# Decoder layer on one core: the first attention unit's load, maxima and the cross-attention's keys and values are put elsewhere, and loops are written out

## The chip, the cores and the metric

The kernel runs on one core of one Trainium2 chip. The metric is the time of one execution on the device in microseconds (us): three runs of the kernel before took 1026.79 to 1032.87 us, with a median of 1028.6 us. A profiled execution is a run of its own, and its time stands beside its span below.

## The reference

A pre-norm decoder layer on x (4 batches, 1024 tokens, 256 wide): blocked self-attention, cross-attention to 77 keys a batch, and a mixture of 8 experts (two of them for each token) with a shared expert. Cut to what matters here:

```python
x = x + attn(layernorm(x))        # 16 heads of 16, blocks of 64 tokens
x = x + xattn(layernorm(x), ctx)  # 77 keys a batch, one head of 256
x = x + ffn(layernorm(x))         # top 2 of 8 experts, and a shared one

# attn: q, k, v = h @ W.T + b. Blocks 0 and 15 see all keys; block i sees block 0,
# blocks i-1, i, i+1 and block 15 (the blocks beside the ends: 0, 1, 2, 15 and 0, 13, 14, 15)
scores = einsum('bhqd,bhkd->bhqk', qx, kx) * scale
ctx = einsum('bhqk,bhkd->bhqd', softmax(scores), vx)
# xattn: k = ctx @ Wk + bk, v = ctx @ Wv + bv, softmax((h @ Wq + bq) @ k.T) @ v
# ffn: y += c[:, e] * (silu(x @ W1 + B1) * (x @ W3 + B3)) @ W2 + B2, over the experts
```

## The kernel before, in words

Each engine runs its own instruction list in order; the lists meet at semaphores. Loads and stores are issued by SyncE (SP) in the order of its list, some small ones by POOL.

**Projections.** The tokens of a batch are taken in two halves of 512; there are eight halves (n = 2b + s). For each half VectorE forms the moments and the normalised rows (`moments`, `norm`), TensorE transposes them (`turn`, banks 6 and 7), ScalarE copies the transposed rows to SBUF (`copy_xT`), TensorE multiplies by the weights (`project`: Q and K in banks 0 to 3, L1210, then V in banks 4 and 5, L1216). ScalarE writes the f16 high part of Q and K (`keep_hi`, L1061), VectorE the rest that the high part leaves (`split`, `qk_lo`, L732) and V plus bias (L739). SyncE stores each half to DRAM (`store`, L563 and L567). `qk_hi`, `qk_lo` and `v_out` have two buffers: the half n waits for the store of half n - 2 (`qk_stored`, `v_stored`). A helper `halves` runs the turn of one half ahead of the projection of another, with a hardware loop over batches 0 to 2.

**The order on SyncE.** After the constants it stores batches 0 and 1, waits for them, loads the first two units (`load_unit`, L584 and L589: per unit 24 transfers to the stacks of K and Q and three of V), and only then stores batches 2 and 3.

**Units.** A unit is one batch and eight heads; there are eight units, each of 18 steps in two groups of 4 heads. In a step TensorE forms the scores of one key tile (`scores`), ScalarE takes their exponential (L1080), and TensorE multiplies by V (`values`, L1293). What is subtracted ahead of the exponential is a maximum of each row, formed in 72 *slots* a unit: TensorE forms scores into one of the two WORK banks (6 and 7, handed out in turn by `Ring`), VectorE takes the maximum (`max_slot`, L762). After a group's 36 slots, `negate`, a transposition on TensorE (`shift`), a copy on VectorE (`keep_shift`) and four small transfers issued by POOL (`shift_rows`, L419) put the maxima into the Q stack; the group's first scores wait for these (`m_in`). Within a unit each step has four slots: in steps 0 to 5 the unit's own last 24, from step 6 on the first 48 of the next unit. The last unit has no slots from step 6 on.

**Ahead of the first unit** stands `first`: its 48 slots by themselves, and between them on TensorE the cross-attention's keys and values (`keys_and_values`: L1330, L1335, L1345, L1351, in banks 0 to 5), which ScalarE and VectorE copy out (`KcT`, `G`, `g0`, `Vc` at L820). The first unit waits for those copies (`gv_kept`).

**Behind the units** come cross-attention and the third layer norm in eight steps, the choice of experts, the shared expert in 16 blocks and the experts in 40 blocks, whose rows POOL adds to the output with indirect transfers. `each_half` and `each_block` run the inner steps of these in hardware loops (three passes of two steps; one and four passes of eight blocks).

Of the kernel before, what the change touches and what calls it, by code (L numbers as in the profile page):

```python
# [39 lines left out]
BEFORE_TURN = 3  # L40
PAIRS = HH // 2
# [47 lines left out]
def ring_places():  # L89
# [5 lines left out]
    for R, (b, hf) in enumerate(units):  # L95
        for q in range(UNIT_STEPS):
# [10 lines left out]
            n += min(BEFORE_TURN, slots)  # L107
            for what in turned:
                places[what] = n
                n += 1  # L110
# [15 lines left out]
def program(nc, x, wq, wk, wv, bq, bk, bv, ctxT, xwqT, xwk, xwv, xbq, xbk, xbv, gateT, w_all, b1, b3, b2, out):  # L126
# [5 lines left out]
    with ExitStack() as ctx:  # L132
# [27 lines left out]
        with ExitStack() as early:  # L160
# [25 lines left out]
            xbv_all = oT[0:KEYS, 0, 0:DIM]  # L186
# [84 lines left out]
        kc_made, kc_kept, gv_made, gv_kept = sem("kc_made"), sem("kc_kept"), sem("gv_made"), sem("gv_kept")  # L271
# [27 lines left out]
        def halves(eng, before, after):  # L299

            before(0, 0)
            with eng.Fori(0, BATCH - 1) as b:
                before(b, 1)
                after(b, 0)
                before(b + 1, 0)
                after(b, 1)
            before(BATCH - 1, 1)
            after(BATCH - 1, 0)
            after(BATCH - 1, 1)

# [10 lines left out]
        def each_half(eng, step):  # L321

            step(0, 0)
            with eng.Fori(0, BATCH - 1) as b:
                step(b, 1, inner=True)
                step(b + 1, 0, inner=True)
            step(BATCH - 1, 1)
# [19 lines left out]
        def each_block(eng, step, count, lead=3):  # L347
# [3 lines left out]
            with eng.Fori(0, (count - BUFS) // BUFS) as quad:  # L351
                for k in range(lead, lead + BUFS):
                    step(Block(quad, 0) + k, None)
# [11 lines left out]
        def _(pool):  # L365
# [39 lines left out]
            with pool.Fori(0, BATCH) as b:  # L405
                rsqrt(b, 0)
                rsqrt(b, 1)
# [139 lines left out]
        def _(sp):  # L547
# [47 lines left out]
            sp.dma_start(xbv_all, xbv.partition_broadcast(KEYS)).then_inc(xw_in, 16)  # L595
# [8 lines left out]
            with sp.Fori(0, 2) as b:  # L604
                store(b, 0)
                store(b, 1)
            for s in range(2):
                sp.wait_ge(qk_stored[s], 64)
                sp.wait_ge(v_stored[s], 64)
            sp.wait_ge(consts, 16)  # L610
            sp.wait_ge(filled_in, 64)
            load_unit(0, 0, False)
            load_unit(0, 1, False)
            with sp.Fori(2, BATCH) as b:
                store(b, 0)
                store(b, 1)
# [3 lines left out]
            with sp.Fori(1, BATCH) as b:  # L620
# [25 lines left out]
            with sp.Fori(0, EXPERTS // 2 - 1) as half:  # L646
# [20 lines left out]
            with sp.Fori(1, SHARED_BLOCKS // BUFS) as quad:  # L667
# [15 lines left out]
            with sp.Fori(1, BLOCKS // BUFS) as quad:  # L683
# [6 lines left out]
        def _(dve):  # L690
# [31 lines left out]
            def split(b, s, ahead=None):  # L722
                n = 2 * b + s
                for i in range(4):
                    if ahead and i == 1:
                        moments(*ahead)
                    if ahead and i == 3:
                        norm(*ahead)
                    dve.wait_ge(hi_made, 4 * n + i + 1)
                    if i == 0:  # L730
                        dve.wait_ge(qk_stored[s], 32 * b)
                    nc.vector.scalar_tensor_tensor(out=qk_lo[s][:, i, :], in0=ps[:, i, :], scalar=qk_bias[:, i:i + 1],  # L732
                                                   in1=qk_hi[s][:, i, :], op0=ALU.add, op1=ALU.subtract).then_inc(qk_split, 1)
                for j in range(2):
                    dve.wait_ge(v_made[s], 2 * b + j + 1)
# [8 lines left out]

            for s in range(2):
                moments(0, s)
                norm(0, s)
            with dve.Fori(0, BATCH - 1) as b:
                for s in range(2):
                    split(b, s, ahead=(b + 1, s))  # L750
            for s in range(2):
                split(BATCH - 1, s)
# [55 lines left out]
            def first():  # L808
                for i in range(GROUP_SLOTS):
                    max_slot(i)  # L810
                negate(0, 0, 0)
                for i in range(GROUP_SLOTS, TURN_FIRST):
                    max_slot(i)
                keep_shift(0, 0, 0)
                for i in range(TURN_FIRST, FIRST_SLOTS):
                    max_slot(i)
                dve.wait_ge(xw_in, 128)
                dve.wait_ge(gv_made, 3)
                for b in range(BATCH):
                    last = nc.vector.tensor_tensor(Vc[0:KEYS, b, :], ps[0:KEYS, 4 + b // 2, 256 * (b % 2):256 * (b % 2) + 256], xbv_all, ALU.add)  # L820
                last.then_inc(gv_kept, 1)

            def unit(b, hf, ahead, prior):
                for q in range(UNIT_STEPS):
# [9 lines left out]
                    if q == SHIFT_AT[0] and ahead:  # L834
                        keep_shift(*ahead, 0)
                    for i in slots[BEFORE_TURN:]:
# [208 lines left out]
        def _(act):  # L1045
            act.wait_ge(w_in, 96)

            def copy_xT(b, s):
                n = 2 * b + s
                act.wait_ge(turned[s], b + 1)  # L1050
                act.wait_ge(v_made[s], 2 * b)
                for c in range(CHUNKS):
                    last = nc.scalar.copy(xnT[s][:, c, :], ps[:, 6 + c, :])
                last.then_inc(xT_copied, 1)

            def keep_hi(b, s):
                n = 2 * b + s
# [5 lines left out]

            halves(act, copy_xT, keep_hi)
# [24 lines left out]
            def first():  # L1089

                act.wait_ge(xw_in, 128)
                for m in range(CHUNKS):
                    act.wait_ge(kc_made, m + 1)
# [459 lines left out]
```

## Time and profile before

| | before |
|---|---|
| median of 3 runs | 1028.6 us |
| profiled execution, its own time | 1039.17 us |
| its span, first to last instruction | 1037.5 us |
| mean granted TensorE clock | 0.895 of 2.4 GHz |
| TensorE busy | 854.9 us (82%) |
| VectorE busy | 654.4 us (63%) |
| ScalarE busy | 452.0 us (44%) |
| POOL busy | 338.4 us (33%) |
| HBM over the span | 91 GB/s |

The page of the profile shows one execution. Its slices give the busy share of each engine over the span in tenths, its chain follows the work that ended last back to what released it, and its groups give the mean time of one instruction and what ended the idle time ahead of it. A TensorE that is busy may run at either of its two clock levels, 1.2 and 2.4 GHz: the granted clock, as a share of 2.4 GHz, tells which (0.50 is 1.2 GHz throughout).

### The profile page before, as it was taken

To read this page: it belongs to the slowest core of one execution; us is meant where nothing else is said; L and a number is where in the kernel's file an instruction comes from. 1 tells how busy PE (TensorE), PEld (TensorE's weight loads), DVE (VectorE), ACT (ScalarE), POOL (GpSimd) and SP (SyncE) were. 2 spreads that over 40 slices of the span, in tenths; PEclk is the share of its full clock that TensorE was granted. 3 is DMA by queue.
4 is the path that set the end of the run, shared out by engine and by line. 5 is a ranking of instruction groups with operands and counts; after the bars stand their busy time and mean duration, and the time that the engine had idled before them with its cause. 6 is when DMAs were issued, how large, how long until landed. Compare 5 with 4: busy or idle time off the path is not lost.

```text
span 1037.5 us, 29954 instructions
## 1 busy us (share of the span) xinstructions
PE 854.9 (82%) x11046; PEld 600.6 (58%) x11047; DVE 654.4 (63%) x1500; ACT 452.0 (44%) x787; POOL 338.4 (33%) x345
## 2 busy tenths in 40 slices
PE   2999578999898989898987687873599499999991
PEld 1565334555555555555554576763499378888881
DVE  5663477777777767776762477665666356666661
ACT  1331103555555545554555334432244145656551
POOL 5010000111111111111112245344377516777766
PEclk9999897999999999999998565655699799999997
DMA  5647800131313131313000992221443465667642
GB/s 161 209 141 178 260 1 3 34 78 35 78 35 77 34 77 35 77 34 76 4 4 17 303 293 89 81 73 49 168 153 107 140 196 96 101 117 118 115 80 26
DMA packets 107131, 102.54 MB, mean 99 GB/s; under 512 B 13939, under 2 KB 96576, under 8 KB 106896
## 3 DMA queue, kind: packets, MB, share of 16 engines
q1 hardware_dynamic: 90384, 83.65, 28.9%
q0 software_dynamic: 16640, 17.36, 9.4%
q8 instruction: 80, 1.31, 0.5%
q14 instruction: 27, 0.22, 0.1%
HBM read 46.93 MB, written 47.06 MB: 91 GB/s over the span
## 4 chain that ended last, share of the span: by engine, by line
PE 58%; DVE 19%; issue 8%; SPq 6%; DMA 5%; POOL 2%; ACT 1%; DVEq 0%; POOLq 0%; ACTq 0%
PE banks L1502 13%; DVE mx L762 11%; PE banks L1293 10%; PE banks L1515 6%; PE banks L1243 5%; PE banks L1210 4%; SPq L640 3%; PE banks L1244 2%; PE banks L1482 2%; PE banks L1239 2%; SPq L584 2%; PE banks L1266 2%; PE banks L1321 2%; PE banks L1216 2%; PE banks L1455 2%
## 5 line engine op out<-in xcount | busy, mean ns | idle before, releaser
L762 DVE TENSOR_REDUCE mx<-banks 128x1 f32<-128x320 f32 (+2 forms) x576 | 278.8, 523 | 99.7 <-PE banks L1244 65.2
L1080 ACT ACTIVATE probs<-banks 128x640 f32<-128x640 f32 (+1 forms) x288 | 208.5, 776 | 188.8 <-PE banks L1274 159.8
L1502 PE MATMUL banks<-xT,w_hi 128*128 128x256 f16 x896 | 160.8, 278 | 3.8 <-issue 1.8
L1293 PE MATMUL banks<-probs,v 128*32 128x128 f32 (+2 forms) x3840 | 131.6, 274 | 1.2 <-ACT probs L1080 0.5
L1502 PE MATMUL banks<-xT,w_lo 128*128 128x256 f16 x448 | 124.4, 278 | 0.0
L1293 PEld LDWEIGHTS banks<-probs,v 128*32 128x32 f32 x3840 | 90.7, 111 | 29.8 <-issue 6.4
L1502 PEld LDWEIGHTS banks<-xT,w_hi 128*128 (+1 forms) x896 | 89.1, 99 | 18.5 <-issue 5.7
L419 POOL DMA_DIRECT2D q_stack<-mT x64 | 32.0, 506 | 201.7 <-DVE mT L782 201.3
L1243 PE MATMUL banks<-k_stack,q_stack 128*64 128x128 f16 x768 | 87.5, 241 | 12.3 <-DVE mx L762 3.7
L426 POOL TENSOR_TENSOR x_rows<-x_rows,att 128x256 f32<-128x256 f32 x32 | 23.1, 722 | 223.0 <-DVE att L805 223.0
L1150 ACT CAST xT<-banks 128x512 f16<-128x512 f32 x56 | 32.8, 586 | 135.6 <-PE banks L1482 135.6
L1244 PE MATMUL banks<-k_stack,q_stack 128*64 128x192 f16 (+1 forms) x768 | 88.1, 249 | 0.0
L1515 PE MATMUL banks<-w_hi,xT 128*128 (+1 forms) x448 | 83.1, 273 | 4.0 <-ACT xT L1171 2.4
L1036 DVE TENSOR_TENSOR xT<-banks,xT 128x512 f16<-128x512 f32 x56 | 38.6, 691 | 71.1 <-ACT xT L1150 70.9
L1243 PEld LDWEIGHTS banks<-k_stack,q_stack 128*64 128x64 f16 x768 | 41.8, 108 | 65.5 <-DVE mx L762 44.4
L519 POOL DMA_INDIRECT slots<-rows,slot x64 | 63.9, 999 | 38.3 <-issue 38.3
L1002 DVE SCALAR_TENSOR_TENSOR xn<-banks,b_sb,xn 128x256 f32<-128x256 f32 x112 | 49.1, 479 | 28.3 <-PE banks L1502 13.5
L1515 PE MATMUL banks<-w_lo,xT 128*128 (+1 forms) x224 | 61.0, 272 | 0.0
L1268 PE MATMUL banks<-q_stack,k_stack 50*64 50x256 f16 x896 | 54.6, 288 | 5.3 <-issue 4.5
L1239 PE MATMUL banks<-k_stack,q_stack 128*64 128x512 f16 x256 | 47.0, 406 | 13.3 <-DVE mx L762 11.2
L1161 ACT ACTIVATE xn<-banks,b_sb 128x256 f32<-128x256 f32 x112 | 47.1, 472 | 14.4 <-PE banks L1502 9.5
L1515 PEld LDWEIGHTS banks<-w_hi,xT 128*128 128x128 f16 x448 | 43.6, 97 | 15.3 <-issue 8.5
(185 smaller groups left out, 1536.2 us busy)
## 6 DMA issues: line engine op xcount, KB each, us to landing
slots<-blank SPq DMA_DIRECT2D x10, 1060.0 KB, 15.8
w_raw<-in_w_all SPq DMA_DIRECT2D x9, 768.0 KB, 5.5
k_stack<-qk_parts SPq DMA_DIRECT2D x96, 64.0 KB, 2.2
q_stack<-qk_parts SPq DMA_DIRECT2D x96, 64.0 KB, 2.1
blk_rows<-slots SPq DMA_DIRECT2D x20, 265.0 KB, 3.1
w_raw<-slots SPq DMA_DIRECT2D x20, 265.0 KB, 3.3
v_rows<-v_out SPq DMA_DIRECT2D x16, 272.0 KB, 4.0
v<-v_rows SPq DMA_DIRECT2D x8, 544.0 KB, 4.3
```

The costliest lines, as they stand in the source:

```text
L519: pool.indirect_dma_start(out=slots, out_offset=bass.IndirectOffsetOnAxis(ap=slot[:, k, t:t + 1], axis=0), in_=rows[:, t, :], in_offset=No ...
L762: nc.vector.tensor_reduce(mx[:, pair, col:col + 1], WORK[r][:, 0:width], AX.X, ALU.max).then_inc(work_used[r], 1)
L1002: last = nc.vector.scalar_tensor_tensor(out=h_f[a.k % 2][:, m, :], in0=ps[:, 4 + a.k % 2, GROUP * m:GROUP * m + GROUP], scalar=b3_sb[:, e, ...
L1080: nc.scalar.activation(probs[q % 3][:, 2 * p:2 * p + 2, 0:width], ST[p][:, :, 0:width], ACT.Exp, scale=SCALE).then_inc(exped[p], 1)
L1161: last = nc.scalar.activation(sil[a.k % 2][:, m, :], ps[:, 2 + a.k % 2, GROUP * m:GROUP * m + GROUP], ACT.Silu, bias=b1_sb[:, e, m:m + 1], ...
L1239: last = nc.tensor.matmul(out_, queries, K[:, 512 * piece:512 * piece + 512], start=True, stop=True)
L1243: nc.tensor.matmul(out_[:, 0:P], queries, K[:, 0:P], start=True, stop=True)
L1244: last = nc.tensor.matmul(out_[:, P:P + band.stop - band.start], queries, K[:, band], start=True, stop=True)
L1268: last = nc.tensor.matmul(S[64 * half:64 * half + 64, 0:256].rearrange("p (a q) -> p a q", a=2), keys, Q.rearrange("p (a q) -> p a q", q=P ...
L1293: last = nc.tensor.matmul(PO[32 * k:32 * k + 32, bank, at:at + tokens.stop - tokens.start], V[hf][:, which, key_tile, h * VW:h * VW + 32], ...
L1502: last = nc.tensor.matmul(ps[:, base + r, GROUP * m:GROUP * m + GROUP], w[:, e, which, c, P * m:P * m + P], (x_lo if lo else x_hi)[r][:, c ...
L1515: last = nc.tensor.matmul(ps[:, 6 + r, DIM * t:DIM * t + DIM], (h_lo if lo else h_hi)[r][:, c, P * t:P * t + P], w[:, e, 2, c, :], start=( ...
```

## The change

- SyncE stores batch 0 only, loads the first unit (`load_first(0)`: whole stacks, 12 transfers of twice the size, and three of V), stores batch 1, loads the second unit, and stores batches 2 and 3.
- V comes ahead of Q and K in a half; the transposed rows of the next half go into V's banks 4 and 5, between the half's second and third product. Banks 6 and 7 are free for slots.
- The 48 slots of the first unit stand in pieces between the products of halves 3 to 7: 4, 11, 11, 10 and 12 of them. `negate` stands at the end of half 6, the transposition of its result in half 7 behind V.
- Cross keys and values are formed in the last unit, in seven pieces at steps 7 to 10 and 13 to 15, in the WORK banks; VectorE copies each out. `gv_kept` and its kin are gone. `xbv_all` gets a tile of its own.
- All hardware loops become straight code, on every engine.

The core of the diff (what is left out repeats one of these on another engine, or replaces a loop by straight code in the same way):

```diff
+CONTEXT_AT = (7, 8, 9, 10, 13, 14, 15)
+
+PIECES = ("v0", "v1", "qk0", "qk1", "turn", "qk2", "qk3")
+FIRST_IN_HALF = {3: (0, 0, 0, 0, 1, 1, 2), 4: (2, 2, 2, 1, 1, 2, 1), 5: (2, 2, 2, 1, 1, 2, 1), 6: (2, 2, 1, 1, 1, 2, 1), 7: (2, 2, 2, 2, 0, 2, 2)}
...
         def each_half(eng, step):
 
             step(0, 0)
-            with eng.Fori(0, BATCH - 1) as b:
+            for b in range(0, BATCH - 1):
                 step(b, 1, inner=True)
                 step(b + 1, 0, inner=True)
             step(BATCH - 1, 1)
...
-            with sp.Fori(0, 2) as b:
-                store(b, 0)
-                store(b, 1)
-            for s in range(2):
-                sp.wait_ge(qk_stored[s], 64)
-                sp.wait_ge(v_stored[s], 64)
+            store(0, 0)
+            store(0, 1)
             sp.wait_ge(consts, 16)
             sp.wait_ge(filled_in, 64)
-            load_unit(0, 0, False)
-            load_unit(0, 1, False)
-            with sp.Fori(2, BATCH) as b:
+            for s in range(2):
+                sp.wait_ge(qk_stored[s], 32)
+                sp.wait_ge(v_stored[s], 32)
+            load_first(0)
+            store(1, 0)
+            store(1, 1)
+            load_first(1)
+            for b in range(2, BATCH):
                 store(b, 0)
                 store(b, 1)
...
+            def split(n):
+                b, s = divmod(n, 2)
...
                 for j in range(2):
+                    slots(("v0", "v1")[j])
                     dve.wait_ge(v_made[s], 2 * b + j + 1)
...
+                    if j == 1 and n == 2 * BATCH - 1:
+                        keep_shift(0, 0, 0)
+                for i in range(4):
+                    slots(f"qk{i}")
+                    if i == 1 and n + 2 < 2 * BATCH:
+                        moments(b + 1, s)
+                    if i == 3 and n + 2 < 2 * BATCH:
+                        norm(b + 1, s)
+                    dve.wait_ge(hi_made, 4 * n + i + 1)
...
+                    if i == 1:
+                        slots("turn")
+                if n == 2 * BATCH - 2:
+                    negate(0, 0, 0)
...
+            def project(n):
...
+                        slots(("v0", "v1")[t // 2])
+                if n == 2 * BATCH - 1:
+                    shift(0, 0, 0)
+                for i in range(4):
+                    need(pe, qk_split, 4 * (n - 1) + i + 1)
...
+                    slots(f"qk{i}")
+                    if i == 1:
+                        if n + 1 < 2 * BATCH:
+                            turn(n + 1)
+                        slots("turn")
...
+            def context(k):
+
+                r, n = ring.next()
+                pe.wait_ge(work_used[r], n)
+                if k < 2:
                     for c in range(CHUNKS):
...
+                        last = nc.tensor.matmul(WORK[r][:, 0:BATCH * KEYS], xw[1][:, c, P * k:P * k + P], ctx_sb[:, c, :], start=(c == 0), stop=(c == 1))
...
             def first():
...
+                turn(0)
+                for n in range(2 * BATCH):
+                    project(n)
+                pe.wait_ge(qk_split, 8 * BATCH)
+                pe.wait_ge(v_kept, 4 * BATCH)
...
+                    if not ahead and q in CONTEXT_AT:
+                        if q == CONTEXT_AT[0]:
+                            pe.wait_ge(xw_in, 128)
+                        context(CONTEXT_AT.index(q))
                     more(MAX_SLOTS)
```

## Rows read from the trace of the kernel before

**Rows 1.** The page's chain that ended last, shares of the span by engine

```profile
PE 58%; DVE 19%; issue 8%; SPq 6%; DMA 5%; POOL 2%; ACT 1%; DVEq 0%; POOLq 0%; ACTq 0%
```

**Rows 2.** Stretches: length, busy PE, PEld, DVE, ACT, POOL, clock, DMA share, GB/s

```profile
57.86:69.06 11.20, 11.20 (x43) 6.91 (x42) 7.32 (x21) 3.82 (x6) 1.27 (x2) 1.00 0.46 149
126.00:160.60 34.60, 24.95 (x193) 11.40 (x193) 25.62 (x58) 2.06 (x5) 2.31 (x4) 0.92 0.11 36
521.10:566.00 44.90, 37.82 (x870) 23.61 (x869) 18.43 (x50) 28.54 (x39) 5.51 (x9) 0.92 0.01 3
```

**Rows 3.** Order of time, projections: start, length, engine, line, operation [idle before, releaser]

```profile
34.59 1.04 PE L1201 MATMUL banks<-ident,probs 128*128 128x128 f32 x8
35.47 3.60 PE L1210 MATMUL banks<-probs,wq_sb 128*128 128x512 f32 x8
...
46.66 3.60 PE L1210 MATMUL banks<-probs,wq_sb 128*128 128x512 f32 x8
...
57.86 2.31 PE L1210 MATMUL banks<-probs,wq_sb 128*128 128x512 f32 x5
...
101.63 0.41 SPq L563 DMA_DIRECT2D qk_parts<-qk_hi  x1
...
109.08 2.42 ACT L1061 ACTIVATE qk_hi<-banks,qk_bias 128x512 f16<-128x512 f32 x4 [16.36 <-DMA qk_parts<-qk_lo]
...
112.68 6.05 PE L1210 MATMUL banks<-probs,wq_sb 128*128 128x512 f32 x8 [10.74 <-DVE qk_lo L732]
```

**Rows 4.** Groups by line, 126 to 160.7 us: busy us, mean ns | idle before

```profile
L762 DVE TENSOR_REDUCE mx<-banks 128x1 f32<-128x320 f32 (+2 forms) x48 | 23.2, 529 | 8.7 <-PE banks L1244 5.9 <-PE banks L1239 1.4 <-PE banks L1241 1.0
...
L1335 PE MATMUL banks<-xw,ctx_sb 128*77 128x256 f32 x16 | 4.4, 395 | 0.0
...
L1330 PE MATMUL banks<-ctx_sb,xw 128*128 128x308 f32 x8 | 2.6, 448 | 0.0
...
L1351 PE MATMUL banks<-KcT,xb_sb 128*1 128x308 f32 x4 | 1.2, 422 | 0.0
```

**Rows 5.** Order of time: two slots in a row, and the first unit's start

```profile
132.58 0.25 PE L1243 MATMUL banks<-k_stack,q_stack 128*64 128x128 f16 x2
...
132.74 0.23 PE L1243 MATMUL banks<-k_stack,q_stack 128*64 128x128 f16 x2
...
160.64 1.07 PE L1266 MATMUL banks<-q_stack,k_stack 50*64 50x512 f16 x8 [2.00 <-DVE Vc L820]
```

**Rows 6.** Stretches with the loads, and transfers: count, KB each, median us to landing

```profile
73.60:101.60 28.00, 28.00 (x102) 17.61 (x100) 12.79 (x36) 6.27 (x10) 2.54 (x4) 1.00 0.67 157
101.60:112.60 11.00, 0.33 (x2) 0.00 (x0) 2.80 (x5) 2.42 (x4) 0.00 (x0) 0.76 1.14 319
...
k_stack<-qk_parts SPq DMA_DIRECT2D x96, 64.0 KB, 2.2
...
v_rows<-v_out SPq DMA_DIRECT2D x16, 272.0 KB, 4.0
v<-v_rows SPq DMA_DIRECT2D x8, 544.0 KB, 4.3
...
qk_parts<-qk_hi SPq DMA_DIRECT2D x8, 512.0 KB, 3.0
```

**Rows 7.** Order of time, ScalarE: one step's exponentials, first unit and last unit

```profile
168.54 1.30 ACT L1080 ACTIVATE probs<-banks 128x640 f32<-128x640 f32 x2 [2.38 <-PE banks L1274]
...
526.40 1.30 ACT L1080 ACTIVATE probs<-banks 128x640 f32<-128x640 f32 x2 [0.22 <-PE banks L1274]
```

**Rows 8.** Last unit: scores behind the shifts' transfer, and the stretch that follows

```profile
544.50 1.07 PE L1266 MATMUL banks<-q_stack,k_stack 50*64 50x512 f16 x8 [2.26 <-DMA q_stack<-mT]
...
545.00:550.00 5.00, 4.83 (x60) 1.93 (x56) 0.00 (x0) 4.69 (x5) 0.00 (x0) 0.50 0.01 3
```

**Rows 9.** A matmul that waited for nothing shown; the queue that brings code

```profile
484.66 0.19 PE L1273 MATMUL banks<-q_stack,k_stack 50*64 50x64 f16 x1 [2.08 <-issue]
...
q8 instruction: 80, 1.31, 0.5%
```

More of the change, by code:

```diff
@@ L350, in each_block @@
                 step(Block(0, i), range(count))
[L351 removed]
+            for quad in range(0, (count - BUFS) // BUFS):
                 for k in range(lead, lead + BUFS):
@@ L403, in rsqrt @@
                 nc.gpsimd.tensor_tensor(rstd[s][:], var_eps[:], halves_neg[:], ALU.pow).then_inc(rstd_ready, 1)
-            with pool.Fori(0, BATCH) as b:
+            for b in range(0, BATCH):
                 rsqrt(b, 0)
@@ L619, in _ @@
                 sp.wait_ge(v_stored[s], 32 * BATCH)
-            with sp.Fori(1, BATCH) as b:
+            for b in range(1, BATCH):
                 load_unit(b, 0, True)
@@ L644, in keep_rows @@
                 sp.dma_start(rows[:, bass.ds(HALF * n, HALF), 0:DIM], xn3[s][:]).then_inc(rows_kept[s], 16)
-            with sp.Fori(0, EXPERTS // 2 - 1) as half:
+            for half in range(0, EXPERTS // 2 - 1):
                 for s in range(2):
@@ L666, in _ @@
                 load_shared(Block(0, k))
-            with sp.Fori(1, SHARED_BLOCKS // BUFS) as quad:
+            for quad in range(1, SHARED_BLOCKS // BUFS):
                 for k in range(BUFS):
@@ L682, in _ @@
                     sp.dma_start(dst, src).then_inc(base_out, 16)
-            with sp.Fori(1, BLOCKS // BUFS) as quad:
+            for quad in range(1, BLOCKS // BUFS):
                 for k in range(BUFS):
@@ L720, in _, with slots @@
             dve.wait_ge(w_in, 96)
[L722 to L733, printed above, removed]
+            def split(n):
+                b, s = divmod(n, 2)
+                def slots(piece):
+                    for i in first_slots(n, piece):
+                        max_slot(i)
                 for j in range(2):
+                    slots(("v0", "v1")[j])
                     dve.wait_ge(v_made[s], 2 * b + j + 1)
@@ L743, in split @@
                     last.then_inc(v_kept, 1)
[L745 to L752, printed above, removed]
+                    if j == 1 and n == 2 * BATCH - 1:
[7 more added lines that the diff above has]
+                    dve.wait_ge(hi_made, 4 * n + i + 1)
+                    if i == 0:
+                        dve.wait_ge(qk_stored[s], 32 * b)
+                    nc.vector.scalar_tensor_tensor(out=qk_lo[s][:, i, :], in0=ps[:, i, :], scalar=qk_bias[:, i:i + 1],
+                                                   in1=qk_hi[s][:, i, :], op0=ALU.add, op1=ALU.subtract).then_inc(qk_split, 1)
+                    if i == 1:
+                        slots("turn")
+                if n == 2 * BATCH - 2:
+                    negate(0, 0, 0)
             ring = Ring()
```

171 lines of the change are left out of this document (78 added, 93 removed).

## The prediction, made before the changed kernel was run

> **What bounds the kernel now.** I read the page first, then the program by stretches, then the order of time around the two stretches that the diff rewrites, and at last the stages that only lose a loop.
>
> The chain of waits on the page is 58% TensorE and 19% VectorE [rows 1]: there is no single bound, so each stage has to be read by itself. The stretches [rows 2] show three kinds. From 57.86 to 69.06 us (one half batch of projections, half n=3) TensorE is busy for all 11.20 us and VectorE for 7.32: the projections are bound by TensorE, with 3.9 us of VectorE free in each half. From 126.0 to 160.6 (the first unit's 48 maxima and the cross keys and values) TensorE is busy for only 24.95 of 34.60 us, VectorE for 25.62, ScalarE for 2.06: two engines wait for each other in turns. From 521.1 to 566.0 (the last unit) TensorE has 37.82 of 44.90, and no maxima to form in its second part.
>
> The order of time gives one more loss [rows 3]. Halves start every 11.19 and 11.20 us (35.47, 46.66, 57.86), but the eighth only at 112.68, after 10.74 us of idle TensorE. The row above it has the reason: the first `qk_hi` of that half (109.08) waited 16.36 us for the landing of `qk_lo`. SyncE issued that store's partner at 101.63, since all loads of the first two units stood ahead of it in its queue.
>
> **The change part by part.** Times below are of the profiled execution (1039.17 us in all, span 1037.5); its median runs take 1028.6, and I carry the difference over.
>
> *The stretch 126.0 to 160.6 goes, and with it the 10.74 us.* I build the new front forward. In the kernel before the second half starts at 35.47, after a transposition of 1.04 us for the third half [rows 3]. The new order gives that transposition to the inside of a half, so the second half starts at about 34.4. Seven halves more of 11.20, the last without the next one's 1.04, end at 34.4 + 7 x 11.2 - 1.0 = 111.8, if nothing is put between them and no store or load is late.
>
> *48 maxima between the projections.* For TensorE a slot is two heads' matmuls. When nothing holds it, one slot starts 0.16 us after the other (132.58 and 132.74 [rows 5]); the twelve slots of 512 columns take longer. Bounds for one slot: 0.16 from below; 0.48 from above, which is VectorE's time for a maximum (23.2 us for 48 [rows 4]) and would be the price if TensorE waited for each. I take 0.2, near the first, because a piece has two slots at most and there are two banks, so the reductions run beside the next projection: 9.6 us. VectorE must have the room. The fullest halves (n=4 and 5) carry 11 slots: 7.32 + 11 x 0.48 = 12.6 us of VectorE beside 11.2 + 11 x 0.2 = 13.4 of TensorE. That fits, but with less than 1 us to spare, and VectorE takes it in order: the slot after `turn` waits behind the moments of the next batch, and the half's last `qk_lo` ends some 2 us into the next half. For that I add 0.5 us in each of four halves, 2.0. The end of the projections is then 111.8 + 9.6 + 2.0 = 123.4. The first unit still waits for the last `qk_lo`, as it waits now 2.00 us for VectorE's `Vc` [rows 5]: 125.4 against 160.6. That is 35.2 us earlier.
>
> *The loads.* `load_first(0)` can issue when half 1 is stored, about 54 us (half 1 ends at 45.6, its last `qk_lo` some 2 us later, the four stores take about 2 us to issue, and one lands after 4.0 us [rows 6]). The first slot, in half 3 behind `qk2`, wants its twelve K and Q transfers at about 66.6. By size a unit's K and Q are 24 x 64 KB, 1.6 MB, its V 1.1 MB, a half's stores 1.6 MB [rows 6]. The loads of before ran at 157 GB/s with the transfer engines 0.67 busy, and the busiest stretch had 319 [rows 6]. At 157 / 0.67 = 234 GB/s, my estimate, K and Q land at about 61, V at 66, and the stores of half 2 behind them at 71 to 72, where half 4's V wants them at about 70.7: one microsecond late. Bounds: 319 GB/s, nothing late; 157 GB/s, V at 71 and the stores at 81, 10 us late, and about 2 more at half 6. I charge 1.0. Loading ahead of the stores of halves 4 to 7 is the same for the later stores, but there the slots have stretched the halves to 13 us and more. The wait for `v_stored` sits on VectorE ahead of `qk_lo`; what queues behind it is the next half's maxima, and TensorE behind those.
>
> *The first unit's clock.* Now the unit starts at the lower level of 1.2 GHz: its third pair of exponentials waits 2.38 us (168.54), where the same step of the last unit waits 0.22 (526.40) [rows 7]. Ahead of it the TensorE of before had been idle by turns. Behind full projections with one gap of 2 us it may stay at 2.4 GHz. Bounds 0 to 2.2; I take half, 1.2 us gained.
>
> *Cross keys and values in the last unit.* They cost TensorE 2.6 + 4.4 + 2.6 + 1.2 = 10.8 us, in seven pieces ([rows 4]; of the two groups of 2.6 us, L1330 and L1345, one is shown). In the last unit steps 7 and 8 have room: 2.26 us of idle TensorE before 544.50, waiting for the transfer of the shifts. Behind it 545 to 550 runs at 1.2 GHz (0.50), 4.83 busy of 5 [rows 8]; without the idle gap before it TensorE would be at 2.4 GHz and have about 2.4 us free there beside ScalarE's 4.69. The three pieces at steps 13 to 15 meet steps that TensorE nearly fills. So 10.8 - 2.3 - 2.5 = about 6.0 us are added. Bounds: -2 (all hidden and the clock regained) to 13 (nothing hidden, and two copies of VectorE waited for). Their VectorE copies (seven pieces, each of one or two instructions like the maxima, 0.48 each [rows 4]) have an idle engine. The old wait for them at 158 to 160.6 is in the 35.2 already.
>
> *Loops written out.* I charge nothing. The step from the second half to the third crosses the end of a loop's pass, the next doesn't: 11.19 and 11.20 us [rows 3]. Behind the units the chain goes through TensorE, VectorE, ScalarE and POOL with the same instructions as before, and none of their waits is on a loop's counter.
>
> Sum: -35.2 + 1.0 - 1.2 + 6.0 = -29.4. The profiled execution would take 1009.8, the median 1028.6 - 29.4 = 999.2, so 999 us.
>
> A rule that says otherwise: the Trainium skill, "Runtime: NRT & Kernel Launch", section "Instruction fetch mechanics", has it that a taken branch breaks the sequential prefetch and can stall an engine until its target is fetched, so that unrolled code is preferable. By that rule the loops written out would give something back; the two equal paces above speak against it here. I keep it as a rival, priced from rows.
>
> **The rivals.**
>
> *The maxima are not hidden (1011).* VectorE's 3.9 free microseconds are cut up by waits, each slot costs TensorE its 0.48. Then 48 x 0.48 = 23.0 instead of 11.6: 11.4 us more, 1010.6. For it: 12.6 of 13.4 us in two halves. Against: two banks, pieces of two.
>
> *The stall is moved, not removed (1010).* At 157 GB/s the stores of half 2 are 10 us late behind the first load. For it: the same queue order cost 10.74 us. Against: the row of 319 GB/s, and one unit ahead of a store now, not two.
>
> *Branches cost after all (978).* On TensorE some 7 taken branches go (2 in the projections, 2 in cross-attention, 3 in the experts). If each costs a gap like that before 484.66, which is 2.08 us with nothing to wait for [rows 9], and about 1 us of lower clock behind it: 7 x 3 = 21, 978. Against: the equal paces.
>
> *Slower: the straight code comes late (1040).* The gap at 484.66 is in the middle of a step, between matmuls that wait for nothing, after heavy loading; code arrives in 80 packets on the same transfer engines as the data [rows 9]. New code, never run twice, has to be fetched everywhere, and the loads now fall into the projections. If every fourth of some 85 packets gave such a gap, 21 x 2.08 = 44 us less the two or so of that kind now: 999 + 41 = 1040. It turns the result at 15 gaps. Against: the units, straight code already, take 39 TensorE instructions per us (870 + 869 in 44.9 us), a half of projections 7.6 (43 + 42 in 11.2) [rows 2], so that code has five times as long to come in.
>
> **How the numbers follow.** Forecast 999: 0.72, its own range 989 to 1009. Maxima not hidden 0.10, stall moved 0.08, branches 0.05, late code 0.05. 0.5% (about what this measurement can tell from no change) is 5 us. All but the last are faster; of the last I put 0.04 above 1034 and the rest near no change, and take another 0.03 from the sum as a whole for effects behind the units (clock and transfers fall differently there): faster 0.92, same 0.03, slower 0.05. The range for 8 in 10 reaches from 986 (all of the last unit's pieces hidden, front without lateness) to 1013 (maxima or stores on the path).
>
> **What would show it.** Right: no idle of 10 us on TensorE before the last half; halves at 11.2, then 13 to 14 us from n=4; the first exponential at about 126; the granted clock at full in the first unit; the last unit 6 us longer. Wrong: `qk_lo` or V adds waiting for `qk_stored` or `v_stored` behind the loads; TensorE waiting for `mx` in the projections; gaps on TensorE without a releaser; a stretch from the last unit to the end that changes by more than 5 us.

## The result, and the profile after

The kernel after takes 999.85 us (median of four runs, 999.02 to 1007.76) against 1030.08 before (four runs); the ratio is 0.9725, 95% interval 0.9666 to 0.9784. The forecast was 999.0, range 986 to 1013. The profiled execution took 999.02 us, its span 997.3, the mean granted clock 0.919.

The total came out as forecast, the terms did not. The front (all up to the first exponential) gained about 9 us less than its term, the last unit cost about 4 less, and the rest came from stages that stood in the sum at nothing.

The page of the kernel after: its chain (shares of the span by engine, answering [rows 1]) and the queues that bring code [rows 9].

```profile
PE 54%; DVE 20%; issue 9%; DMA 9%; POOL 3%; ACT 2%; SPq 1%; POOLq 1%; ACTq 0%; DVEq 0%
...
q8 instruction: 93, 1.52, 0.7%
q14 instruction: 37, 0.30, 0.1%
```

The order of time on TensorE in the kernel after (start, length, instruction, count, [idle before, releaser]) answers [rows 3] and [rows 5]:

```profile
34.81 3.62 PE L1239 MATMUL banks<-wv_sb,probs 128*128 128x256 f32 x16
38.26 3.60 PE L1250 MATMUL banks<-probs,wq_sb 128*128 128x512 f32 x8
...
46.00 3.62 PE L1239 MATMUL banks<-wv_sb,probs 128*128 128x256 f32 x16
...
57.20 1.03 PE L1239 MATMUL banks<-wv_sb,probs 128*128 128x256 f32 x4
...
67.98 0.41 PE L1270 MATMUL banks<-k_stack,q_stack 128*64 128x512 f16 x2 [2.86 <-DMA q_stack<-qk_parts]
...
73.03 2.00 PE L1239 MATMUL banks<-wv_sb,probs 128*128 128x256 f32 x8
...
88.11 1.99 PE L1239 MATMUL banks<-wv_sb,probs 128*128 128x256 f32 x8
90.04 0.25 PE L1274 MATMUL banks<-k_stack,q_stack 128*64 128x128 f16 x2
...
90.44 2.00 PE L1239 MATMUL banks<-wv_sb,probs 128*128 128x256 f32 x8
...
101.53 0.25 PE L1274 MATMUL banks<-k_stack,q_stack 128*64 128x128 f16 x2 [0.51 <-DVE mx L779]
...
103.97 0.48 PE L1239 MATMUL banks<-wv_sb,probs 128*128 128x256 f32 x1
...
118.72 2.00 PE L1239 MATMUL banks<-wv_sb,probs 128*128 128x256 f32 x8
...
124.41 0.22 PE L1282 MATMUL banks<-ident,mm 128*64 128x128 f16 x1 [0.67 <-DVE mx L779]
...
135.46 0.63 PE L1297 MATMUL banks<-q_stack,k_stack 50*64 50x512 f16 x8 [1.60 <-DVE qk_lo L764]
```

Read V's starts (L1239): 34.81, 46.00, 57.20 are 11.2 us apart; 73.03, 88.11, 103.97, 118.72 are 15.8, 15.1, 15.9 and 14.8 apart. No idle of 10 us is left, but a half with slots takes 15 us, not 13 to 14, and the first slot waits 2.86 us for its load.

To see where the rest came from, the span is cut at the same events in every trace: the first exponential of unit (0,0), the first, the 25th and the last of POOL's row additions to `x_rows` (from the first to the 25th are six units), and the first transfer of dispatch and of the scatter.

| stretch, us | before, the trace read for the prediction | before, a second trace | after | change against the second |
|---|---|---|---|---|
| to the first exponential | 161.33 | 161.98 | 135.91 | -26.1 |
| first unit | 34.20 | 34.14 | 32.11 | -2.0 |
| six units | 309.82 | 308.20 | 304.05 | -4.2 |
| to the last row addition | 60.02 | 60.91 | 62.55 | +1.6 |
| cross-attention, routing | 173.41 | 171.06 | 167.25 | -3.8 |
| shared expert | 108.32 | 108.62 | 108.29 | -0.3 |
| from the scatter to the end | 190.40 | 189.69 | 187.14 | -2.6 |

These add up to -37.3 us between two executions, and to -40.2 from the first column; the medians differ by 30.2. So, by the medians, 7 to 10 us of the table belong to the executions shown and not to the change; in which stages is not known.

### The profile page after: what moved, and what is told of

Its sections match the earlier page's. It is cut to its first block, busy times and chain, and to the rows that moved or that the text cites. A ratio compares the mean times of both kernels' runs of the same rounds, so it can differ in the third digit from the quotient of the medians.

```text
span 997.3 us, 28643 instructions
## 1 busy us (share of the span) xinstructions
PE 834.9 (84%) x11046; PEld 590.7 (59%) x11046; DVE 653.3 (66%) x1504; ACT 449.1 (45%) x781; POOL 337.7 (34%) x344
## 3 DMA queue, kind: packets, MB, share of 16 engines
q8 instruction: 93, 1.52, 0.7%
## 4 chain that ended last, share of the span: by engine, by line
PE 54%; DVE 20%; issue 9%; DMA 9%; POOL 3%; ACT 2%; SPq 1%; POOLq 1%; ACTq 0%; DVEq 0%
DVE mx L779 11%; PE banks L1324 10%; PE banks L1520 8%; PE banks L1274 5%; PE banks L1250 4%; PE banks L1533 4%; PE banks L1239 3%; PE banks L1275 2%; POOL y L537 2%; PE banks L1460 2%; PE banks L1270 2%; DMA y<-y_more,blk_rows 2%; PE banks L1435 2%; PE banks L1297 2%; PE banks L1352 2%
## 5 line engine op out<-in xcount | busy, mean ns | idle before, releaser
L1324 PE MATMUL banks<-probs,v 128*32 128x128 f32 (+2 forms) x3840 | 128.7, 269 | 0.2
L1274 PE MATMUL banks<-k_stack,q_stack 128*64 128x128 f16 x768 | 87.0, 238 | 11.8 <-DVE mx L779 2.0
L1275 PE MATMUL banks<-k_stack,q_stack 128*64 128x192 f16 (+1 forms) x768 | 87.0, 244 | 1.5 <-issue 1.5
L1274 PEld LDWEIGHTS banks<-k_stack,q_stack 128*64 128x64 f16 x768 | 41.5, 107 | 70.4 <-DVE mx L779 40.8
L1030 DVE SCALAR_TENSOR_TENSOR xn<-banks,b_sb,xn 128x256 f32<-128x256 f32 x112 | 49.2, 479 | 20.9 <-PE banks L1520 11.6
L1089 ACT ACTIVATE qk_hi<-banks,qk_bias 128x512 f16<-128x512 f32 x32 | 22.0, 687 | 81.1 <-PE banks L1250 81.1
L1299 PE MATMUL banks<-q_stack,k_stack 50*64 50x256 f16 x896 | 51.8, 284 | 0.3 <-ACT probs L1108 0.3
```

What stands on the lines that cost most here:

```text
L1030: last = nc.vector.scalar_tensor_tensor(out=h_f[a.k % 2][:, m, :], in0=ps[:, 4 + a.k % 2, GROUP * m:GROUP * m + GROUP], scalar=b3_sb[:, e, ...
L1274: nc.tensor.matmul(out_[:, 0:P], queries, K[:, 0:P], start=True, stop=True)
L1275: last = nc.tensor.matmul(out_[:, P:P + band.stop - band.start], queries, K[:, band], start=True, stop=True)
L1299: last = nc.tensor.matmul(S[64 * half:64 * half + 64, 0:256].rearrange("p (a q) -> p a q", a=2), keys, Q.rearrange("p (a q) -> p a q", q=P ...
L1324: last = nc.tensor.matmul(PO[32 * k:32 * k + 32, bank, at:at + tokens.stop - tokens.start], V[hf][:, which, key_tile, h * VW:h * VW + 32], ...
```

## The experiments

**The kernel before again, and its loops written out.** The first is unchanged; the second has only this, at all eleven places:

```diff
-            with eng.Fori(0, BATCH - 1) as b:
+            for b in range(0, BATCH - 1):
```

> The kernel before, unchanged, for a second trace of it. Theory A (the profiled execution shown before the prediction, 1039.17 us, was a slow sample of the kernel, in its cross-attention and its last stage): about 1030 us, front as before (first exponential at 161), eight cross-attention steps that add up to 5 to 8 us less than in the first trace. Theory B (these stages are so slow whenever the loops are there): the same stages again, 36 to 37 us from the first POOL instruction of dispatch (738.8) back to the cross-attention's start as in the first trace.

> The kernel before with every loop written out and nothing else changed. Theory A (loops cost nothing, term 0 of the prediction): 1030 us, ratio 1.00. Theory B (the 12 us that the units and cross-attention were faster after the change than forecast are the loops'): 1018 us, ratio 0.988, the gaps without a releaser between units (1.3 to 2.1 us each) smaller than 1 us.

The kernel before: 1035.38 us median, ratio to the other runs of itself 1.0005 (0.9984 to 1.0027). Its cross-attention took 171.06 instead of 173.41 and its first six full units 308.20 instead of 309.82: the stages vary by some 2 us between executions, so B, not A, for most of the time. With the loops written out: 1050.64 us, ratio 1.013 (1.0077 to 1.0183). Slower, which neither theory had. The six units took 321.93 us.

**The kernel after with the loops put back** (cross-attention, expert blocks, SyncE's later loads and stores, POOL's first):

```diff
-            for b in range(0, BATCH - 1):
+            with eng.Fori(0, BATCH - 1) as b:
                 step(b, 1, inner=True)
```

> The kernel after with the loops put back wherever the front does not need them gone (cross-attention, expert blocks, SyncE's stores from batch 2 and loads, POOL's first loop). Theory A (loops cost nothing): 1000 us, the same as the kernel after. Theory B (the loops in cross-attention and the experts cost 6 to 12 us): 1006 to 1012 us, and its cross-attention steps back at 17.0 to 17.2 us.

1007.1 us, ratio 0.9738 (0.9709 to 0.9767): not to be told from the kernel after (0.9725). Cross-attention 169.76 us, within the 167.3 to 171.0 of all variants of the kernel after. Theory A for the loops as such; the 14 us that the straight version of before lost needed another cause.

**The same code further along.** TensorE gets instructions ahead of its first wait that only count up a semaphore which nothing waits for:

```diff
+            for _ in range(128):
+                pe.sem_inc(waited_apart, 1)
             pe.wait_ge(consts, 3)
             pe.wait_ge(w_in, 96)
```

> The kernel after, with 128 semaphore instructions put ahead of TensorE's first wait, where it waits for the inputs anyway: all of its later code stands 128 instructions further on. Theory A (what the units lose to gaps without a releaser hangs on which instruction stands where the code is fetched: 12 us more in the kernel before with its loops written out than with them, 4 us less after the change): the stretch from the first to the last row addition of x_rows, 366.6 us after the change, moves by 3 to 15 us and the gaps stand before other lines. Theory B (position is of no account): 366.6 within 1.5 us.

> The kernel after with 64 semaphore instructions ahead of TensorE's first wait. Theory A (the position within a packet decides, and the dear one is where the packet begins inside the probability-times-value matmuls): the stretch of the units between 329 and 345 us or beyond, gaps before lines that neither the kernel after nor the one with 128 shows. Theory B (any shift costs the same): 345 us.

> The kernel after with 256 semaphore instructions ahead of TensorE's first wait instead of 128. The pages show 1.82 MB of code for 28643 instructions (64 bytes each) in packets of 16.4 kB, so a packet is about 256 instructions. Theory A (what counts is where a packet of code begins): shifted by a whole packet the gaps stand before the same lines as without a pad, the same stretch of the units takes 329 us again (344.9 with 128), and only the cost of the pad itself is left, about 8 us in front: 1008 us. Theory B (the longer the code ahead, the worse, or chance): 340 us or more, 1020 us.

> The kernel before with every loop written out and 128 semaphore instructions ahead of TensorE's first wait. Theory A (the 14 us that the units lose in the kernel with its loops written out come from where the code stands): the stretch from the first to the 25th row addition of x_rows, 347.1 us without the 128, moves by 5 us or more, towards 330 to 335; the whole takes 1030 to 1040 us. Theory B (they come from the loops being gone, on whatever engine): 347 within 2 us, 1050 us and the cost of the 128 instructions (about 4 us in front).

| kernel | shift of TensorE's code | six units, us | ratio of the whole (95%) |
|---|---|---|---|
| after | 0 | 304.05 | 0.9725 (0.9666 to 0.9784) |
| after | 64 | 321.48 | 0.9845 (0.978 to 0.9911) |
| after | 128 | 319.94 | 0.9878 (0.9849 to 0.9907) |
| after | 256 | 308.40 | 0.9946 (0.9912 to 0.9981) |
| before, loops | 0 | 308.20 | 1.0005 (0.9984 to 1.0027) |
| before, straight | 0 | 321.93 | 1.013 (1.0077 to 1.0183) |
| before, straight | 128 | 306.76 | 1.0016 (0.9984 to 1.0049) |

Each row is one trace. The five other variants of the kernel after leave TensorE's code up to the end of the six units where it was and take 303.62 to 306.04 us there, and the kernel before takes 307.95 to 309.82 in three traces, so 16 us is far outside what one kernel varies by.

(The expectations count two rows of additions further, that with 128 to the last row: 329.0, 344.9 and 347.1 there are 304.05, 319.94 and 321.93 here.) The same instructions with the same data take 304 to 322 us, by position alone: a shift of 128 costs the kernel after 16 us and gives the straight kernel before 15 back. Shifted by 256 the kernel after is back within 4.4 us. That is theory A with 128 and, in the units, with 256: 333.41 us by the expectation's count, between its 329 and the 340 of theory B, and its five gaps all stand at the slots' two lines (L1274 and L1275 in the kernel after), as without a pad, where with 64 and 128 some stand among the products with V. The run with 64 does not separate the theories: 346.88 fits B's 345 as well, and the lines of its gaps are lines of gaps with 128 too. The number for the whole with 256 missed: 1029.38 us instead of 1008, since the pad cost 24 us in front, not 8 (last section).

The views that show how: windows of the kernel with 64 (length, busy us of PE, PEld, DVE, ACT, POOL, clock, DMA share, GB/s), the stretch behind one gap and all six units.

```profile
256.00:260.00 4.00, 3.85 (x69) 2.73 (x70) 1.78 (x4) 1.30 (x2) 0.00 (x0) 0.50 0.01 4
...
170.28:491.76 321.48, 288.83 (x5966) 169.92 (x5967) 231.35 (x529) 165.34 (x229) 41.21 (x72) 0.96 0.22 52
```

The order of time in it, SyncE's and TensorE's:

```profile
247.45 1.80 SPq L589 DMA_DIRECT2D v<-v_rows  x3
...
252.72 0.86 PE L1326 MATMUL banks<-probs,v 128*32 128x128 f32 x31
256.15 0.26 PE L1326 MATMUL banks<-probs,v 128*32 128x64 f32 x1 [2.56 <-issue]
```

The kernel after, the same view of its own gap, and the windows of the stretch behind it, its first unit, six units and last unit:

```profile
300.49 0.27 PE L1275 MATMUL banks<-k_stack,q_stack 128*64 128x192 f16 x1 [0.84 <-issue]
```

```profile
300.00:304.00 4.00, 3.34 (x95) 2.37 (x95) 2.47 (x8) 1.46 (x3) 0.00 (x0) 1.00 0.01 4
...
135.91:168.02 32.11, 29.24 (x607) 16.40 (x604) 24.13 (x54) 19.21 (x26) 1.96 (x4) 1.00 0.26 78
...
168.02:472.07 304.05, 278.93 (x5966) 165.25 (x5966) 230.72 (x529) 165.32 (x229) 41.10 (x72) 1.00 0.23 55
...
472.07:534.62 62.55, 58.30 (x1258) 36.79 (x1258) 34.05 (x87) 36.13 (x51) 8.29 (x14) 1.00 0.02 3
```

TensorE stops at 253.58 with one matmul of a group of 32 still to go, waiting for nothing that the profile shows, as the last of a unit's V is carried. It comes back at 256.15, when the transfer engines have stood almost idle for some 2 us (busy share 0.02 from 254 to 255). There are six such gaps of 1.26 to 2.56 us, some 54 us apart, where the kernel after has three of 0.61 to 0.89, some 51 apart, and a fourth of 0.99 that the profile puts down to a maximum. Behind the long gap the granted clock is 0.50 (1.2 GHz) for the next 4 us; behind the short one it stays 1.00. Over the six units TensorE is busy 288.83 us at 0.96 instead of 278.93 at 1.00: of the 17.4 us lost, 9.9 are the same work at the lower level and 7.5 more idle time.

The length of the gaps alone does not price them. The kernel before with its loops has six as well, of 0.72 to 2.08 us, 8.6 in all; written out it has six of 1.30 to 2.20, 10.5 in all. Of the 12 to 14 us between their units, 9 are TensorE's busy time (280.4 and 280.6 us with loops, at 0.99, against 289.3 at 0.96): in the 4 us behind the gaps the clock is 1.00 after four of the six with loops, and 0.50 to 0.60 after five of the six without. With loops the gaps stand among the scores, written out among the products with V; whether that decides the clock was not tested.

That the gaps are code coming late is borne out by the transfers in the same traces. The two lines below are the queue that brings code in the kernel with 64, from 253.4 to 253.5 us, and in the kernel after, from 297.6 to 297.7: one packet starts in each, and its time, 87.6% and 87.4% of 16 engines for 0.1 us, is 1.40 us.

```profile
q8 instruction: 1, 0.02, 87.6%
...
q8 instruction: 1, 0.02, 87.4%
```

The first lands at about 254.8 us and TensorE goes on at 256.15; the second lands at about 299.05 and TensorE goes on at 300.49. In 35 such gaps in the units of six kernels (after with 0, 64, 128 and 256; before with loops and straight), TensorE goes on 1.2 to 1.6 us behind the landing of such a packet of 16384 bytes. In the six units q8 brings 48 or 49 of them, one in some 6 us, for 5966 matmuls and 5966 weight loads: about 250 recorded instructions to a packet. (For the whole program: 1.52 + 0.30 MB of code for 28643 instructions, 64 bytes each, and packets of 16.3 kB on q8, so about 256 in one.) The gaps move with the code, by a period that 256 fits and 64 and 128 don't, and not with the data. That the packet is late because it stands behind V's is an inference: no record tells when it was asked for.

The Trainium skill ("Runtime: NRT & Kernel Launch", section "Instruction fetch mechanics") has code arrive in blocks of 256 instructions and calls the crossing of a boundary "mostly hidden". The 256 agrees with these runs; hidden it was not, by up to 17.4 us in six units. The Trainium skill's rule in the same section, that straight code is preferable to taken branches, gave nothing here: at a position without long gaps the straight kernel before took 306.76 us in the units (with loops 308.20) and 172.47 in cross-attention (171.06 and 173.41).

The three that stand for the table, in the same windows: after with 256, before straight, before straight with 128.

```profile
193.73:502.13 308.40, 280.14 (x5966) 165.91 (x5967) 230.86 (x529) 165.32 (x229) 41.10 (x72) 0.99 0.23 54
```

```profile
196.66:518.59 321.93, 289.33 (x5966) 170.47 (x5968) 230.89 (x529) 165.35 (x229) 41.07 (x73) 0.96 0.22 52
```

```profile
200.19:506.95 306.76, 281.28 (x5966) 166.04 (x5966) 230.54 (x529) 165.34 (x229) 41.20 (x72) 1.00 0.23 54
```

**Only the order on SyncE**, in the kernel before:

```diff
+            store(0, 0)
+            store(0, 1)
...
+            load_unit(0, 0, False)
+            store(1, 0)
+            store(1, 1)
+            load_unit(0, 1, False)
```

> The kernel before with only SyncE's order changed: the loads of unit (0,0) behind batch 0's stores, those of unit (0,1) behind batch 1's. Theory A (the 10.7 us of idle TensorE before the last half come from the loads that stand ahead of the store): about 1020 us, 10 us less than before, halves at 11.2 us throughout. Theory B (the loads and stores are bound by what the transfer engines carry, the stall only moves): 1027 to 1030 us, with the idle time of TensorE before some earlier half.

1021.8 us, ratio 0.9868 (0.9831 to 0.9905). The first exponential comes at 148.40, 13.6 us earlier than in the second trace of before. There 10.4 us were idle time of TensorE before the last half (10.74 in the first trace) and 2.9 were clock: behind the idle time it took 6.34 us from the first eight matmuls to the next row, here 3.43. Theory A, and by the ratio some 14 of the 30 us come from this order alone. ScalarE still waits for a landing, but TensorE does not:

```profile
96.64 1.84 ACT L1062 ACTIVATE qk_hi<-banks,qk_bias 128x512 f16<-128x512 f32 x3 [3.52 <-DMA qk_parts<-qk_lo]
```

**The first slot's wait.** Three variants of the kernel after: V of the first units behind batch 1's stores; the same, and K and Q no longer waiting for V's store; the first slot in half 4.

```diff
             load_first(0)
             store(1, 0)
             store(1, 1)
+            load_first_v(0)
             load_first(1)
+            load_first_v(1)
```

```diff
             for s in range(2):
                 sp.wait_ge(qk_stored[s], 32)
-                sp.wait_ge(v_stored[s], 32)
             load_first(0)
```

```diff
-FIRST_IN_HALF = {3: (0, 0, 0, 0, 1, 1, 2), 4: (2, 2, 2, 1, 1, 2, 1), 5: (2, 2, 2, 1, 1, 2, 1), 6: (2, 2, 1, 1, 1, 2, 1), ...
+FIRST_IN_HALF = {4: (2, 2, 2, 1, 1, 2, 2), 5: (2, 2, 2, 1, 1, 2, 2), 6: (2, 2, 2, 1, 1, 2, 2), ...
```

> The kernel after, with V of the first two units loaded behind the stores of batch 1 instead of right behind K and Q. Theory A (the first slot's wait of 2.86 us is the transfer engines being shared between K and Q and a V that nobody needs before 135 us): the wait falls under 1 us, half 3 is 13 us instead of 15.7, the first exponential at about 133.5, 2 to 3 us less in all. Theory B (K and Q take that long by themselves, or the stores of half 2 take V's place beside them): wait still 2 to 3 us, first exponential at 136, time unchanged.

> The kernel after with K and Q of the first unit loaded as soon as batch 0's K and Q are stored, without the wait for its V, and V of the first two units behind the stores of batch 1. The order of TensorE's instructions is the same. Theory A (K and Q are late by what stands ahead of them: 1.9 us of waiting for V's store): the first slot's wait of 2.86 us falls to 1 us or less, the first exponential comes 2 us earlier counted from the second half's start (101.1 us after it in the kernel after). Theory B (the transfers are bound by what is carried beside them): the wait stays at 2 us or more. In the whole time 2 us are within the uncertainty either way.

> The kernel after, with the first slot in half 4 instead of half 3: 12 slots in each of the halves 4 to 7. Theory A (the price of a slot is its own on TensorE, 0.33 to 0.42 us, wherever it stands, and the load is the only loss in half 3): half 3 back at 11.2 us, halves 4 to 6 longer by 0.4 to 0.8 each, first exponential at about 133, 2 to 3 us less than after. Theory B (VectorE is the bound in halves 4 to 6, with 12.3 of 15.1 us): TensorE waits for maxima, halves 4 to 6 at 16.5 or more, first exponential at 136 or later.

TensorE's order of time, V late:

```profile
67.86 0.41 PE L1274 MATMUL banks<-k_stack,q_stack 128*64 128x512 f16 x2 [1.94 <-DMA q_stack<-qk_parts]
68.20 3.67 PE L1254 MATMUL banks<-probs,wk_sb 128*128 128x512 f32 x4
```

K and Q early as well:

```profile
66.29 0.41 PE L1275 MATMUL banks<-k_stack,q_stack 128*64 128x512 f16 x2 [0.98 <-DMA q_stack<-qk_parts]
```

The first slot in half 4, TensorE and, ahead of it, VectorE:

```profile
75.93 0.76 DVE L748 TENSOR_TENSOR v_out<-banks,bv_all 128x256 f32<-128x256 f32 x2 [4.33 <-DMA v_rows<-v_out]
...
77.34 0.30 PE L1272 MATMUL banks<-k_stack,q_stack 128*64 128x256 f16 x2 [2.46 <-DVE mx L779]
```

V late (ratio 0.9687, 0.9608 to 0.9766): the first slot starts at 67.86 instead of 67.98. Since half 3 starts 0.8 us later there (58.00 instead of 57.20), the wait falls from 2.86 to 1.94. That is nearer to theory B, with the stores of half 2 in V's place. Behind the wait four products take 3.67 instead of 1.98 us, at a granted clock of 0.53 (68.20 to 71.80), where the kernel after stays at 1.00 behind its longer wait (68.30 to 70.20); the first exponential comes at 137.48.

K and Q early (0.9682, 0.9623 to 0.974): the wait falls to 0.98, and the first exponential comes 99.2 us behind the second half's start (34.99 to 134.22) instead of 101.1: theory A.

The first slot in half 4 (0.9745, 0.9696 to 0.9795): half 3 takes 11.2 us, but half 4 takes 18.4 and half 5 16.0; the first exponential comes at 134.66. Neither theory had the cause. TensorE's wait of 2.46 us is put down to a maximum, but VectorE was not short of time: before 75.93 it stood idle for 4.33 us, until the store of half 2's V had landed, and the maxima stand behind that wait in its list. In the kernel after the same landing holds VectorE for 0.23 us only (at 77.12), as its half 3 is 4.6 us longer.

None of the three can be told from the kernel after in the whole time.

**The cross keys and values twice** on TensorE, in each piece:

```diff
                 pe.wait_ge(work_used[r], n)
+                for _ in range(2):
...
```

> The kernel after, with TensorE's matmuls of the cross keys and values in the last unit done twice in each of the seven pieces (the second overwrites the first with the same values). It prices the term that the prediction put at +6.0 us and the trace shows at +2.5. Theory A (most of the 10.8 us falls into TensorE's idle time, the first 2.3 us of it the wait for the shifts): the idle time is used up by now, so the second copy adds 5 us or more at the full clock. Theory B (ScalarE bounds these steps, TensorE has room for more): 0 to 3 us added.

1009.55 us, ratio 0.979 (0.974 to 0.984). The same window of the last unit as above, here and in the kernel before (second trace):

```profile
471.97:543.20 71.23, 66.92 (x1294) 42.55 (x1294) 34.06 (x87) 36.12 (x51) 8.30 (x15) 1.00 0.01 3
```

```profile
504.32:565.23 60.91, 52.49 (x1222) 32.94 (x1222) 30.05 (x78) 36.09 (x51) 8.31 (x15) 0.94 0.02 4
```

The second copy adds 8.6 us of TensorE (58.30 to 66.92) and 8.7 us to the stretch: theory A, no room is left. So a copy that runs right behind another is 8.6 us at the full clock; the groups of the first copy add up to 3.9 + 2.6 + 2.6 + 1.2 = 10.3 us in the kernel after, also at 1.00. The first copy added only 5.8 to TensorE's busy time, as the clock rose from 0.94 to 1.00 and gave 2.8 to 4.5 back, by the one or the other price. It added 1.6 to the stretch, as TensorE's idle time fell from 8.4 to 4.3 us.

## Why the prediction came out, step by step

- **Second half at 34.4, halves at 11.20:** right (34.81; 11.19 and 11.20).
- **48 slots at 0.2 us, 9.6, and 2.0 for VectorE's order:** too low. Past the halves' 11.2 us (10.2 in the last) and without the idle times, halves 3 to 7 are longer by 1.8, 3.9, 4.2, 3.6 and about 4.1 us: 17.4, or 0.36 a slot. The slot itself is near its price (two in 90.04 to 90.44, 0.20 each). What the sum lacked is that the projections pay too: sixteen products go on at 3.45 us (34.81 to 38.26), 1.73 for eight, but eight with a slot behind them take 1.93 (88.11 to 90.04), and the other pieces (eight products of V, four wider ones of Q or K) 1.91 to 1.93. With 30 pieces of one or two slots that is 30 x 0.2 = 6 us, as much as the 5.8 that were missing. Why the change from products to slots costs 0.2 us was not tested.
- **VectorE as a second bound:** mostly absent. TensorE waits twice for a maximum, 0.51 and 0.67 us, and at the unit's start 1.60 where 2.0 was forecast. The 2.46 us of the variant with 12 slots in a half are no case of it: VectorE itself waited for a store there.
- **Loads 1.0 us late:** right in kind, wrong in place and size; the step that failed is the rate. The loads were issued at 54.51, as forecast. But from 54.50 to 68.00 the transfer engines moved 137 GB/s at a busy share of 1.01, less than the 234 worked out from 157 / 0.67 and less than the lower bound of 157. So K and Q were put at 61, in time, and landed at 67.98: 2.86 us of waiting instead of 1.0. The stores of half 2 were put at 71 to 72, and V's landed at about 77.1. They held VectorE for 0.23 us and TensorE not at all, but by luck: half 3 had grown by the slots and the first wait. The variant without slots in half 3 shows the forecast mechanism, with 4.33 us on VectorE and 2.46 on TensorE behind it.
- **The front** is thus 25.4 us shorter in the profiled pair (161.33 to 135.91) and not 34.2: 5.8 by the slots, 1.9 by the load, 1.2 by the two waits, 0.4 by the start, less 0.4 at the unit's start.
- **First unit's clock, -1.2:** -2.0 here, granted clock 1.00; the variants take 31.9 to 34.6 us, most of them 33.2 to 33.6, so half of the bound was a fair value.
- **Last unit, +6.0:** +1.6 to +2.5. Work 8.6 to 10.3, not 10.8; hidden idle time 4.2, not 2.3; clock 2.8 to 4.5, not 2.5.
- **Loops, 0:** right where the position is held apart. But the units, which stood in the sum at nothing, gained 4.2 to 5.8 us: the gaps add up to 3.3 us where those of before add up to 8.6. That they are short because of where the new code happens to stand is the likely reason, by the pads.
- **Behind the units:** the forecast named a change of over 5 us from the last unit to the end as a sign of error, and the profiled pair shows -6.2 in cross-attention and -3.3 behind the scatter. In the nine traces with the new front cross-attention takes 167.3 to 171.0 (mean 169.6), in the five with the old one 171.1 to 173.7 (172.3); the last stage 184.8 to 189.5 against 187.9 to 191.1. Loops are not the cause, since both groups hold kernels with and without them. What is stays open.
- **The rivals:** "maxima not hidden" was half true in its number (17.4 us, between its 23.0 and the forecast's 11.6), but not in its mechanism, as TensorE seldom waited for a maximum. "The straight code comes late" had 0.05 and was mispriced most of all: it is real on this chip, in the units and not in the front, and two of the three other positions that were run cost 16 to 17 us. There the kernel measures 0.9845 and 0.9878, some 1014 and 1017 us beside 1030, with 1 and 4 us of it the added instructions' own: without these some 1013, the slow end of the range.

So 999 was met by terms that cancelled: a front 9 us worse, against some 4 in the last unit, 5 in the units and the rest behind them. Meeting it within 1 us is luck. The same sum put the profiled execution at 1009.8, and it took 999.02: the profiled execution of before (1039.17) was 10.6 us above its median, that of after 0.8 below, so carrying the difference over to the medians was a step that did not hold either.

## What to carry to other kernels

Price work that is pushed into another stream by what it does to its neighbours, not by its own pace: here every entry cost the surrounding matmuls 0.2 us, as much as a slot. When straight code runs beside bulk loads, move it by half a packet with instructions of no effect and look at the gaps without a releaser and at what packet of code landed just ahead of their end, before a few per cent are put down to anything else. When a wait is put down to an engine, look at what that engine waited for itself. A rate of transfers divided by their busy share need not be a rate that can be had: here the transfer engines were busy throughout at 137 GB/s. A total that agrees is no proof of its terms; cut both traces at the same events first.

## What the runs showed of the hardware that was not expected

- 64 or 128 instructions without effect, ahead of all work on one engine, change six units by 16 to 17 us, and 256 by 4.4.
- In the kernel with 64, a gap of 2.56 us without a releaser is followed by 4 us at a granted clock of 0.50, and over its six units the lower clock costs more (9.9 us) than the idle time (7.5). The length of a gap does not tell: behind 2.86 us of waiting the kernel after stays at 1.00, behind 1.94 the variant with V late falls to 0.53.
- Code arrived on the same transfer engines as the data, and TensorE went on 1.2 to 1.6 us behind the landing of a packet of 16384 bytes in each of 35 gaps.
- With 256 such instructions TensorE's first matmul starts at 40.37 us, waiting for nothing shown, instead of 16.55 after the normalised rows; with 128 the first exponential is 4.2 us later, with 64 1.0. What the time goes to is not shown: the last packet of code on q8 before 40.37 landed at 34.27.

```profile
40.37 1.94 PE L1226 MATMUL banks<-ident,probs 128*128 128x128 f32 x8 [40.37 <-issue]
```
